# Moving the mixer's elementwise work between VectorE, ScalarE and GpSimd

### What does this kernel compute?

```python
x = x + 0.5 * moe(layernorm(x))            # 64 experts, top 8, capacity 128
n = layernorm(x)
xs, z = split(n @ W_in.T)                  # 512 -> 2 x 1024
xc = silu(causal_conv4(xs) + conv_b)
a  = softplus((xc @ W_x.T)[..., :32] @ W_dt.T + b_dt)
out = (xc * a * silu(z)) @ W_out.T         # 1024 -> 512
x = x + (out + n)                          # the mixer's shortcut is the normed input n
x = x + 0.5 * moe(layernorm(x))
```

### What was edited?

VectorE takes the low parts of xc and y and the gate's product from GpSimd, and the small copy that keeps the last three columns from ScalarE. ScalarE takes both norms, as scale times x plus a shift, and the residual, as (rstd + 1) times x plus the same shift. GpSimd keeps the power -0.5, makes the two shifts (128x4), and issues the stores, now right after the second shift. ScalarE's copy of dt's high part moves from the fifth z chunk to the fourth.

```diff
@@ -1148,10 +1153,12 @@
         def norm1(dve, s, i, b):
 
             dve.wait_ge(x_in[b], i * 16 + 16)
-            row_stats(dve, X[b], stats, mv).then_inc(var_made, 1)
-            dve.drain()
+            row_stats(dve, X[b], stats, mv)
+            dve.tensor_scalar(neg_mean[:, :], mv[:, :, 0], -1.0, None, ALU.mult).then_inc(var_made, 1)
+
+        def one_more(dve, s):
             dve.wait_ge(rstd_made, s + 1)
-            normalise(dve, X[b], XN, mv, rstd).then_inc(xn_made, 1)
+            dve.tensor_scalar(rstd_one[:, :], rstd[:, :], 1.0, None, ALU.add).then_inc(one_made, 1)
 
         def low_xt(dve, s, k):
             dve.wait_ge(xt_hi_made, s * KD + k + 1)
@@ -1161,6 +1168,7 @@
         @block.vector
         def _(dve):
             norm1(dve, 0, 0, 0)
+            one_more(dve, 0)
             for k in range(KD):
                 low_xt(dve, 0, k)
 
@@ -1178,9 +1186,26 @@
                         in1=t, op0=ALU.mult, op1=ALU.add)
                     if tap < PAST - 1:
                         dve.drain()
+                    if tap == 0:
+                        dve.tensor_copy(past[b][:, m, :], xs[m % 2][:, GW:GW + PAST])
                 conv.then_inc(conv_made, 1)
                 if m + 2 < MC:
                     take_past(c + 2, m + 2, b)
+
+            def low_xc(c, m):
+                dve.wait_ge(xc_hi_made, c + 1)
+                dve.tensor_tensor(half_lo[m % 2][:, :], gated[:, m, :], half_hi[m % 2][:, :],
+                                  ALU.subtract).then_inc(xc_made, 1)
+
+            def low_y(v, m):
+                dve.wait_ge(y_hi_made, v + 1)
+                dve.tensor_tensor(half_lo[m % 2][:, :], gated[:, m, :], half_hi[m % 2][:, :],
+                                  ALU.subtract).then_inc(y_parts_made, 1)
+
+            def gate(c, m):
+                dve.wait_ge(z_read, c + 1)
+                dve.tensor_tensor(gated[:, m, :], gated[:, m, :], silu_z[m % 2][:, :], ALU.mult)\
+                   .then_inc(gate_made, 1)
 
             def cap(v, m):
                 dve.wait_ge(v_done, v + 1)
@@ -1219,22 +1244,21 @@
                         last = dve.tensor_tensor(X[pb][:, j, :], X[pb][:, j, :], out_ps[j][:, :], ALU.add)
                     last.then_inc(x2_made, 1)
                     dve.drain()
-                    row_stats(dve, X[pb], stats, mv2).then_inc(var2_made, 1)
+                    row_stats(dve, X[pb], stats, mv2)
+                    dve.tensor_scalar(neg_mean2[:, :], mv2[:, :, 0], -1.0, None, ALU.mult)\
+                       .then_inc(var2_made, 1)
                 if not over(s):
-                    convolve(s * MC, 0, b)
-                if not first(s):
-                    if over(s):
-                        dve.drain()
-                    else:
-                        wait(dve, turned, s * KD + KD)
-                    dve.wait_ge(rstd2_made, s)
-                    normalise(dve, X[pb], XN, mv2, rstd2).then_inc(xn2_made, 1)
-                if not over(s):
-                    for m in range(1, MC):
+                    for m in range(MC):
                         convolve(s * MC + m, m, b)
+                        if m >= 1:
+                            low_xc(s * MC + m - 1, m - 1)
                 if not early(s):
                     weigh(s - 2)
                 if not over(s):
+                    low_xc(s * MC + MC - 1, MC - 1)
+                    dve.wait_ge(xc_made, (s + 1) * MC)
+                    for m in range(3):
+                        gate(s * MC + m, m)
 
                     dve.wait_ge(dt_hi_made, s + 1)
                     rows = slice(R, 2 * R)
@@ -1242,17 +1266,16 @@
                        .then_inc(dt_made, 1)
                 nb = 1 - b
                 if not over(s + 1):
-
-                    if first(s):
-                        dve.wait_ge(turned, KD)
-                        dve.wait_ge(res_made, 1)
-                    else:
-                        dve.wait_ge(turned2, s * KD)
                     norm1(dve, s + 1, i + b, nb)
                 if not over(s):
                     v = s * MC
+                    for m in range(3, MC - 1):
+                        gate(v + m, m)
                     cap(v, 0)
+                    gate(v + MC - 1, MC - 1)
                     cap(v + 1, 1)
+                    if not over(s + 1):
+                        one_more(dve, s + 1)
                     dve.wait_ge(gate_made, v + MC)
                     cap(v + 2, 2)
                     for m in range(MC):
@@ -1263,6 +1286,7 @@
                             cap(v + m + 2, m + 2)
                         if not over(s + 1) and m - 1 in XT_TURNS:
                             low_xt(dve, s + 1, XT_TURNS.index(m - 1))
+                        low_y(v + m, m)
                 if not first(s):
 
                     if over(s):
@@ -1315,22 +1339,48 @@
                 wait(act, counts_out, s * 16)
                 act.activation(cnt[:, :], turn_ps[:, :], ACT.Copy).then_inc(counts_read, 1)
 
+            def norm(src, j, scale, bias):
+                return act.activation(XN[:, j, :], src[:, j, :], ACT.Identity,
+                                      bias=bias[:, j:j + 1], scale=scale[:, j:j + 1])
+
+            def norm1(s, b):
+                act.wait_ge(shift_made, s + 1)
+                for j in range(GT):
+                    last = norm(X[b], j, rstd, shift)
+                last.then_inc(xn_made, 1)
+
+            def norm2(s, pb):
+                act.wait_ge(shift2_made, s)
+                for j in range(GT):
+                    last = norm(X[pb], j, rstd2, shift2)
+                last.then_inc(xn2_made, 1)
+
+            def add_xn(s, b, j):
+
+                act.wait_ge(one_made, s + 1)
+                act.activation(X[b][:, j, :], X[b][:, j, :], ACT.Identity,
+                               bias=shift[:, j:j + 1], scale=rstd_one[:, j:j + 1])
+
+            norm1(0, 0)
             for k in range(KD):
                 high_xt(0, k)
+            for j in range(GT):
+                add_xn(0, 0, j)
 
             def body(s, i, b):
+                pb = before(i, b)[1]
                 for m in range(MC):
                     c = s * MC + m
                     if not early(s) and m == 3:
                         keep_counts(s - 2)
+                    if not first(s) and m == 3:
+                        norm2(s, pb)
                     if not first(s) and m >= 5:
                         copy_x2t(s, m - 5)
                     if not over(s):
                         act.wait_ge(xs_done, c + 1)
                         wait(act, conv_made, c - 1)
                         act.activation(xs[m % 2][:, PAST:PAST + GW], chunk_ps[m % 2][:, :], ACT.Copy)
-                        act.wait_ge(past_in, c + 1)
-                        act.activation(past[b][:, m, :], chunk_ps[m % 2][:, GW - PAST:GW], ACT.Copy)
 
 
                         if m < 2:
@@ -1352,10 +1402,12 @@
                         wait(act, gate_made, c - 1)
                         act.activation(silu_z[m % 2][:, :], chunk_ps[m % 2][:, :], ACT.Silu)\
                            .then_inc(z_read, 1)
-                        if m == 4:
+                        if m == 3:
                             act.wait_ge(xp_done, (s + 1) * MC)
                             act.activation(dt_parts[:, :], dt_ps[:, :], ACT.Copy)\
                                .then_inc(dt_hi_made, 1)
+                        if m == 5 and not over(s + 1):
+                            norm1(s + 1, 1 - b)
                 def exps():
                     act.wait_ge(chosen_made, s)
                     act.activation(router.flat(router.expd), router.flat(router.shifted), ACT.Exp)\
@@ -1378,6 +1430,8 @@
                     act.wait_ge(exp_done, v + 1)
                     act.activation(chain[m % 4][:, :], chain[m % 4][:, :], ACT.Ln, bias=1.0)\
                        .then_inc(log_done, 1)
+                    if not over(s + 1) and m >= MC - GT:
+                        add_xn(s + 1, 1 - b, m - (MC - GT))
                 high_y(s * MC + MC - 2, MC - 2)
                 high_y(s * MC + MC - 1, MC - 1)
                 if not first(s):
@@ -1386,10 +1440,13 @@
 
         @block.gpsimd
         def _(pool):
-            pool.wait_ge(var_made, 1)
-            rstd_of(pool, mv, minus_half, rstd).then_inc(rstd_made, 1)
-            pool.wait_ge(xn_made, 1)
-            pool.tensor_tensor(X[0][:, :, :], X[0][:, :, :], XN[:, :, :], ALU.add).then_inc(res_made, 1)
+            def deviation(s):
+                pool.wait_ge(var_made, s + 1)
+                rstd_of(pool, mv, minus_half, rstd).then_inc(rstd_made, 1)
+                pool.wait_ge(rstd_made, s + 1)
+                pool.tensor_tensor(shift[:, :], neg_mean[:, :], rstd[:, :], ALU.mult).then_inc(shift_made, 1)
+
+            deviation(0)
 
             def store_table(s, i, b):
 
@@ -1398,11 +1455,6 @@
 
             def body(s, i, b):
                 pi, pb = before(i, b)
-
-                def low_xc(m):
```

(43 more changed lines are left out.)

### What did one profiled run look like?

The page is one execution under the profiler, slowest core; times in us unless marked ns, Lnnn a source line. Parts: engine busy times, 40 slices in busy tenths (PEclk is TensorE's granted clock), DMA queues, the critical chain, the costliest instruction groups (busy, mean ns, idle before and its releaser), DMA issues. The chain is left out here.

```text
span 2959.6 us, 35902 instructions
## 1 busy us (share of the span) xinstructions
PE 2670.9 (90%) x11266; PEld 1893.4 (64%) x11266; DVE 1566.6 (53%) x2980; ACT 1043.7 (35%) x1927; POOL 1331.6 (45%) x1508
## 2 busy tenths in 40 slices
PE   7875999999949999999999999999999589999997
PEld 6773555555527777777777777777777455555554
DVE  5763122122227779777779777779777412212221
ACT  4540111111115455455455455555455011111111
POOL 2221445444425445455444555444454045444543
PEclk9556999999979999999999999999999599999999
DMA  6646999999930111011111011111010579999996
GB/s 224 202 150 207 324 341 337 320 331 331 331 94 1 43 45 47 7 42 46 46 44 47 4 45 46 46 45 35 16 45 32 193 253 331 333 308 319 337 334 184
DMA packets 146068, 478.42 MB, mean 162 GB/s; under 512 B 32672, under 2 KB 32928, under 8 KB 145728
## 3 DMA queue, kind: packets, MB, share of 16 engines
q1 hardware_dynamic: 102976, 368.14, 34.7%
q0 software_dynamic: 43008, 109.34, 14.0%
HBM read 384.85 MB, written 92.57 MB: 161 GB/s over the span
## 5 line engine op out<-in xcount | busy, mean ns | idle before, releaser
L1454 PE MATMUL c_chunk<-c_xt_hi,w_in_hi 128*128 128x512 f32 x1024 | 417.6, 408 | 2.3 <-DVE c_xt_lo L1158 1.4
L1455 PE MATMUL c_chunk<-c_xt_lo,w_in_hi 128*128 128x512 f32 x1024 | 410.4, 401 | 0.0
L1456 PE MATMUL c_chunk<-c_xt_hi,w_in_lo 128*128 128x512 f32 x1024 | 409.8, 400 | 0.0
L1176 DVE SCALAR_TENSOR_TENSOR c_temp<-c_xs,c_taps,c_temp 128x512 f32<-128x512 f32 x384 | 369.2, 964 | 27.9 <-ACT c_temp L1340 6.1
L1404 POOL TENSOR_TENSOR c_half_lo<-c_gated,c_half_hi 128x512 fp32r<-128x512 f32 x128 | 200.5, 1566 | 257.7 <-ACT c_half_hi L1302 257.7
L1438 POOL TENSOR_TENSOR c_half_lo<-c_gated,c_half_hi 128x512 fp32r<-128x512 f32 x128 | 166.3, 1299 | 179.5 <-ACT c_half_hi L1310 179.5
L1454 PEld LDWEIGHTS c_chunk<-c_xt_hi,w_in_hi 128*128 128x128 f32 x1024 | 196.5, 192 | 48.4 <-DVE c_xt_lo L1158 1.8
L1456 PEld LDWEIGHTS c_chunk<-c_xt_hi,w_in_lo 128*128 128x128 f32 x1024 | 195.9, 191 | 48.1
L1455 PEld LDWEIGHTS c_chunk<-c_xt_lo,w_in_hi 128*128 128x128 f32 x1024 | 196.2, 192 | 44.4
L1492 PE MATMUL c_out<-c_w_out_hi,c_half_hi 128*128 128x512 f32 x512 | 211.5, 413 | 13.4 <-ACT c_half_hi L1310 13.4
L1493 PE MATMUL c_out<-c_w_out_lo,c_half_hi 128*128 128x512 f32 x512 | 208.6, 407 | 0.0
(11 more groups left out here) (202 smaller groups left out, 5162.3 us busy)
## 6 DMA issues: line engine op xcount, KB each, us to landing
ma_w<-moe_w SPq DMA_DIRECT2D x192, 768.0 KB, 7.2
mb_w<-moe_w SPq DMA_DIRECT2D x192, 768.0 KB, 7.2
r_x<-x SPq DMA_DIRECT2D x16, 1024.0 KB, 6.0
x<-r_x SPq DMA_DIRECT2D x16, 1024.0 KB, 4.6
c_x<-x SPq DMA_DIRECT2D x16, 1024.0 KB, 5.6
x<-c_x POOLq DMA_DIRECT2D x16, 1024.0 KB, 4.8
out<-c_x POOLq DMA_DIRECT2D x16, 1024.0 KB, 4.8
w_stage<-w_in SPq DMA_DIRECT2D x16, 256.0 KB, 7.3
```

Of the source, the lines that this page charges most:

```text
L1176: conv = dve.scalar_tensor_tensor(out=t, in0=xs[m % 2][:, tap:tap + GW], scalar=taps[:, m, tap:tap + 1], in1=t, op0=ALU.mult, op1=ALU.add)
L1454: pe.matmul(bank, a[0], b[0], start=start, stop=False)
L1455: pe.matmul(bank, a[0], b[1], start=False, stop=False)
L1456: return pe.matmul(bank, a[1], b[0], start=False, stop=stop)
```

### How fast was the old version?

| | |
|---|---|
| time, median of 3 | 2961.4 us (2954.59 to 2966.83) |
| the profiled execution: time, span | 2961.15 us, 2959.6 us |
| TensorE busy | 2670.9 us, 90% |
| VectorE busy | 1566.6 us, 53% |
| ScalarE busy | 1043.7 us, 35% |
| GpSimd busy | 1331.6 us, 45% |
| taps of the convolution, VectorE, 384 of 128x512 | 369.2 us, mean 964 ns |
| low parts of xc, GpSimd, 128 of 128x512 | 200.5 us, mean 1566 ns |
| low parts of y, GpSimd, 128 of 128x512 | 166.3 us, mean 1299 ns |
| gate's product, GpSimd, 128 of 128x512 | 167.7 us, mean 1319 ns |
| SiLU of z, ScalarE, 128 of 128x512 | 76.1 us, mean 596 ns |

### What did the forecast say?

TensorE was taken to bound the mixer, with VectorE pacing both critical places. Gains of 1.7 + 0.6 + 1.0 = 3.3 us a step, times 16, gave 53 us, less some 4: 2912 us, 8 in 10 between 2878 and 2948.

### Did it help?

Run time went down by 0.95%.

The changed kernel takes 2930.91 us (median of 5 runs, 2926.72 to 2936.23) against 2961.4 us; the ratio is 0.9905 with a 95% interval of 0.9881 to 0.993. The profiled execution took 2936.23 us, its span is 2934.6 us.

A forecast was written before the change was run, and what follows sets the result against it.

The forecast's parts named there:

- the largest term: Convolution chunks: norm 2 leaving VectorE ends TensorE's waits of 1.2 us for a low part and 0.5 for a high part.
- TensorE bounds the mixer: Mixer, 16 steps of about 80 us: TensorE busy 76.33 us; idle 3.7 and clock about 3.2 leave at most 6.9.
- the short times: VectorE without large GpSimd tiles: three tap products take 2.40 us instead of 3.28, a product 0.69 instead of 1.57.
- 3.4 forecast: VectorE's convolution chunk: taps 2.40, low part 0.69, two small copies of 0.17 us; 3.4 us against some 3.45 before.
- Norm 2 on ScalarE, sized at 2.4 us: ScalarE takes norm 2 ahead of its fourth chunk, about 2.4 us by 0.6 us activations; two chunk banks should just hide it.
- The softplus start gains 0.6 us: End of z half: norm 1 (4.8 us) leaves VectorE, softplus starts about 1 us sooner, saving some 0.6 us a step.
- The wait ahead of the output product: Softplus start: of TensorE's 0.9 us wait ahead of the output product, some 0.6 us was to go.
- 1.0 us a step comes back from the clock: TensorE in the mixer: with fewer gaps, its granted clock, 0.96 in the mean, gives back 1.0 us a step.
- About 4 us for ScalarE's serial work at the mixer's start: Mixer's start: ScalarE's serial work costs some 4 us once, taken off the total gain.

### Why the time fell by 30 us, and what the prediction got right and wrong

**The main cause.** The change also moved ScalarE's copy of dt's high part from the fifth z chunk to the fourth. That one line, alone in the kernel before, took it from 2962.3 to 2926.1 us (ratio 0.9873, 0.9843 to 0.9903), as much as the full change gained (0.9905, 0.9881 to 0.993). Before, VectorE ran the low part of dt, the statistics, norm 1 and the first cap of softplus (its first instruction there, which ScalarE's exponential waits for) in one row behind that copy. In the step read closely the row ended 1.3 us after ScalarE was ready for it; TensorE waited 0.46, 0.62 and 0.88 us in short order, and its clock fell to the lower level for some 3 us behind them, as in ten of the fourteen steps from the second to the fifteenth. With the copy 2.8 us earlier, and norm 1 down from 4.82 to 2.89 us with less of GpSimd's work beside it, the row is hidden: the waits are 0.46 and 0.47 us and the clock falls there in none of the fourteen. Five kernels with the early copy and the products on GpSimd, whichever engine had the norms and the residual, lay between 0.9885 and 0.9900 with the intervals overlapping (products alone back 0.9886, and from there norm 2 back 0.9894, the residual back 0.9900, norm 1 back 0.9889, norm 2 and the residual back 0.9885).

**The forecast of 2912 us in a range of 2878 to 2948.** The time, 2930.9 us, lies inside and the direction is right, but the gain is 30.5 us instead of 49, and its cause was not the one given. The line that moves the copy wasn't in the sum at all. That the time still lay in the range is in part luck: the largest term gave 0.1 us a step instead of 1.7, and gains in the clock and at the transposes of norm 2, which were sized low or not foreseen, made up for much of the difference.

**TensorE bounds the mixer, with 6.9 us a step of gaps and clock to be had.** Right in kind: the gain came from its gaps and its clock. A step took 88.9 us and not the 80 or so that were assumed, which the terms of the sum don't depend on.

**Everything on VectorE falls to the short times, once GpSimd has no large tiles.** Right: taps 964 to 748 ns, low parts 0.69 us on VectorE; a convolution chunk took 3.2 us of VectorE in the trace after (3.4 forecast). With 24 unused products a step put back on GpSimd, the changed kernel took 3034.9 us. But the shorter times do no more than pay for the products that VectorE took over. With the products alone returned to GpSimd, and the taps at 1003 ns, the kernel took 2925.3 us (0.9886), no more than with them on VectorE.

**Norm 2 leaves VectorE, and with it 1.7 us a step of TensorE's waits for the parts of xc go.** This step, the largest term of the sum, failed. Those waits came to 28.4 us over the mixer before and 27.0 us after, 0.1 us a step. With the products on GpSimd and norm 2 on ScalarE they fell to 6.7 us, and with norm 2 alone put back from there they rose to 29.4 us, so the removal of norm 2 would have done it; but with the products on VectorE each low part stands behind the next chunk's taps, and TensorE waited some 1.1 us for the first parts in one step and twice 1.7 to 2.0 us in the next. Placing the first chunk and its low part earlier only moved the wait to the second low part (1.85 us) and cost time (2946.2 us). And even where the waits went, the transposes of norm 2 waited for ScalarE instead (33.2 us), so the time was much the same (2925.3 us). Norm 2 on ScalarE, sized at 2.4 us, took 2.9 us for its four tiles (0.80 us each, overlapping a little).

**The softplus start gains 0.6 us, since norm 1 leaves VectorE.** The size came out right only in sum: 24.2 us of waits in that stretch became 15.1 over some fifteen steps, 0.6 us each. The wait ahead of the output product, which was the one named, lost 0.4 us (0.88 to 0.48); a wait of 0.62 us ahead of it, which was not named, went; and a new one of 0.33 us came later in the stretch. The reason isn't needed: with norm 1 back on VectorE, the early copy kept and the products on GpSimd, the kernel took 2932.0 us (0.9889). Whether norm 1's move would have done it with the copy left late, no run shows.

**1.0 us a step comes back from the clock.** The loss, 1 minus the granted clock summed over 920 to 2172 us, was 35.9 us over 14.1 steps and became 15.2 over 14.5, 1.5 us less a step: the mechanism was right and the size somewhat low. It is the largest single term of the 2.30 us by which a step became shorter; the terms read here add up to some 2.7 us, and what lies between isn't resolved.

**About 4 us for ScalarE's serial work at the mixer's start.** It was about 1.7 us, once the later issue of the load is taken off.

**Not foreseen:** the transposes of norm 2 wait less in the full change (14.8 to 3.4 us, 0.8 us a step), and TensorE waits newly for ScalarE's read of a chunk behind norm 2 (4.1 us).

What stays open: whether the full change is slower than the one line alone, as the intervals of 0.9905 and 0.9873 overlap; and whether the copy is needed in the full change. The one line is shown to be enough by itself, but no run left the copy late with norm 1 on ScalarE. In a step of the changed kernel read closely VectorE sat idle for 3.5 us behind the statistics, more than the 2.8 us by which the copy was moved, so norm 1's move may have hidden the row by itself as well.

### What carries over to other kernels?

When an engine that bounds the kernel waits, follow the row of work behind the wait back to what started it. Here an operand was ready a whole chunk before ScalarE's program took it (the last product of dt ended at 1364.7 us, the copy began at 1370.9), and moving that one copy was worth as much as moving it together with 36 tiles a step between three engines. When a change has several parts, put each alone into the old kernel before crediting the largest one; the smallest line may carry it. Take it out of the full change too: only both runs tell whether it was enough and whether it was needed. Moving work off a slow helper onto a nearly full engine can cancel itself even if every instruction gets faster.

### What did the runs show of the hardware that was not expected?

GpSimd slows VectorE by the kind of operands. Means in 960 to 2100 us, before and after the change: the taps, both large inputs in SBUF, 960 and 748 ns; the softplus instruction of the same kind with one input in PSUM, 738 and 745 ns; the low part of x transposed, from PSUM and SBUF, 676 and 680 ns; the statistics, 681 and 681 ns. A norm tile, one large SBUF input, took 547 ns at the median and 1528 at most. The Trainium skill's page "GPSIMD Engine Reference" (section 1, Specifications) says that GpSimd shares its SBUF interfaces with VectorE instructions that have two SBUF inputs or run in a two-port mode. The trace agrees for the taps with their two SBUF inputs; which mode the norm tile ran in no run here shows. The small copy of 128x3 between two SBUF tiles suffers too: beside unused GpSimd products it took 743 ns in the mean instead of 191, and of the 77 copies in the mixer that took over 0.4 us, 75 ended within 0.06 us of the end of a GpSimd product: one that began at 1189.33 us ended at 1190.44, and the product beside it, begun at 1189.06, at 1190.42.

Short waits close together cost the clock where a longer one alone did not. A lone wait of 1.11 us in the changed kernel left the matmuls at 0.39 us; waits of 0.46, 0.62 and 0.88 us one after the other brought them to 0.63 us. In the steps two to fifteen no clock fall followed any of the eight lone waits of 0.96 to 1.47 us in the changed kernel, and one followed the three short waits in ten of fourteen steps before the change. Taking 1.0 us out of the latter (0.46 and 0.48 us are left) saved 1.7 us more in clock at that place, by the two windows of 4 us before the change whose clock was 0.82 and 0.75.
